# Attention row maxima: one transpose for both query tiles, a small ScalarE copy, and a GpSimd spread

**Trace summary.** How to read it: one execution, slowest core, us unless ns; L and a number is a source line. 1 busy time by engine, 2 the same in 40 slices (tenths; PEclk the granted TensorE clock), 3 DMA queues, 4 the chain that set the end, 5 groups by cost and what they waited for, 6 DMA issues and landing times.

```text
span 913.1 us, 19073 instructions
## 1 busy us (share of the span) xinstructions
PE 893.2 (98%) x6877; PEld 819.2 (90%) x6877; DVE 684.3 (75%) x1090; ACT 629.5 (69%) x1097; POOL 487.4 (53%) x330
## 2 busy tenths in 40 slices
PE   8999999999999999999999999999999999999997
PEld 7998888888887899999999999987789999899997
DVE  6457676668546578888888888986978888887754
ACT  5524434575435678888888889886678787887862
POOL 0220000135344897686877868773276667376663
PEclk9999999999999999999999999999999999999999
DMA  8565775777754898656556565556143343224221
GB/s 334 211 240 193 294 276 226 285 274 307 273 190 122 228 314 249 207 185 187 181 180 211 183 187 178 181 189 228 50 139 137 140 164 113 93 94 183 93 93 47
DMA packets 80792, 174.83 MB, mean 191 GB/s; under 512 B 7728, under 2 KB 57680, under 8 KB 78160
## 3 DMA queue, kind: packets, MB, share of 16 engines
q1 hardware_dynamic: 80016, 173.63, 55.1%
q10 hardware_dynamic: 704, 0.23, 0.1%
HBM read 161.51 MB, written 11.53 MB: 190 GB/s over the span
## 4 chain that ended last, share of the span: by engine, by line
PE 84%; DVE 6%; ACT 4%; DMA 3%; issue 2%; SPq 0%; DVEq 0%; POOL 0%; ACTq 0%
PE bank L51 21%; PE bank L53 20%; PE bank L52 20%; PE bank L1427 3%; PE bank L1456 3%; PE bank L1457 3%; PE bank L579 3%; PE bank L1861 2%; PE bank L2148 2%; PE bank L1472 2%; DMA ring<-in_L_xattn_Wq_dram 1%; PE bank L1439 1%; PE bank L337 1%; DVE runmax L2439 1%; PE bank L1107 1%
## 5 line engine op out<-in xcount | busy, mean ns | idle before, releaser
L1038 POOL TENSOR_TENSOR wl<-ring,wh 128x1024 fp32r<-128x1024 f32 x68 | 162.1, 2410 | 0.0
L51 PE MATMUL bank<-act_all,W_all 128*128 128x256 f32 (+1 forms) x512 | 153.6, 300 | 1.4 <-POOL W_all L2389 1.0
L51 PE MATMUL bank<-act_all,wh 128*128 128x256 f32 x512 | 146.0, 285 | 0.8 <-DVE qq L1667 0.8
L52 PE MATMUL bank<-act_all,wh 128*128 128x256 f32 x512 | 144.1, 281 | 0.0
L53 PE MATMUL bank<-act_all,wl 128*128 128x256 f32 x512 | 143.6, 281 | 0.0
L53 PE MATMUL bank<-act_all,W_all 128*128 128x256 f32 (+1 forms) x512 | 143.6, 280 | 0.0
L543 POOL TENSOR_TENSOR xa_WT_l<-ring,xa_WT_h 128x1024 fp32r<-128x1024 f32 x16 | 43.7, 2750 | 172.9 <-ACT xa_WT_h L538 163.1
L2389 POOL TENSOR_TENSOR W_all<-rnd,W_all 128x512 fp32r<-128x512 f32 x72 | 92.3, 1293 | 56.5 <-ACT W_all L2274 51.3
L1674 DVE TENSOR_TENSOR pl<-bank,ph 128x512 f16<-128x512 f32 x128 | 88.1, 688 | 42.2 <-ACT ph L1603 38.0
L1035 POOL CAST wh<-ring 128x1024 fp32r<-128x1024 f32 x68 | 69.2, 1047 | 66.9 <-PE bank L53 64.7
L51 PEld LDWEIGHTS bank<-act_all,W_all 128*128 128x128 f32 x512 | 96.6, 189 | 2.6 <-POOL W_all L2389 1.6
(11 more groups left out here) (279 smaller groups left out, 2605.9 us busy)
## 6 DMA issues: line engine op xcount, KB each, us to landing
ring<-in_ctx_dram SPq DMA_DIRECT2D x16, 2048.0 KB, 7.8
ring<-in_L_attn_Wq_rope_dram SPq DMA_DIRECT2D x32, 1024.0 KB, 6.5
ring<-in_L_ffn_W_dram SPq DMA_DIRECT2D x14, 2048.0 KB, 7.6
panel<-in_L_ffn_W_dram SPq DMA_DIRECT2D x48, 512.0 KB, 4.2
w1p<-in_L_ffn_W_dram SPq DMA_DIRECT2D x16, 512.0 KB, 4.2
ring<-in_L_xattn_Wq_dram SPq DMA_DIRECT2D x2, 2048.0 KB, 11.8
ring<-in_L_xattn_Wk_dram SPq DMA_DIRECT2D x2, 2048.0 KB, 7.8
ring<-in_L_attn_Wo_dram SPq DMA_DIRECT2D x4, 1024.0 KB, 5.6
```

Source lines behind the costliest of these rows:

```text
L51: pe.matmul(out, lh, rh, start=start, stop=False, skip_group_check=True)
L52: pe.matmul(out, lh, rl, start=False, stop=False, skip_group_check=True)
L1038: pool.tensor_tensor(half_of(l, i), half_of(r, i), f32(half_of(h, i)), ALU.subtract).then_inc(w_lo, 1)
```

**Timings so far.**

| what | value |
|---|---|
| time, median of 3 runs | 915.36 us |
| profiled execution, its own time / span | 915.0 us / 913.1 us |
| busy over the span: PE, DVE, ACT, POOL | 98%, 75%, 69%, 53% |
| 300 to 400 us: PE, DVE, ACT, POOL busy | 99.22, 75.28, 81.18, 80.62 us |
| 400 to 500 us: PE, DVE, ACT, POOL busy | 100.00, 86.52, 85.77, 76.47 us |
| 500 to 600 us: PE, DVE, ACT, POOL busy | 100.00, 87.93, 87.32, 78.44 us |
| PE waiting for DVE, 310 to 620 us | 1.8 us in all |
| granted TensorE clock | 1.00 in every stretch above |

**Computes.**

```python
q_c = (c_q @ Wq_up).reshape(b, s, N_HEADS, HEAD_DIM)      # HEAD_DIM 8
q_r = (x @ Wq_rope).reshape(b, s, N_HEADS, ROPE)          # ROPE 64
k_c = (c_kv @ Wk_up).reshape(b, s, N_HEADS, HEAD_DIM)
v_c = (c_kv @ Wv_up).reshape(b, s, N_HEADS, HEAD_DIM)
k_r = x @ Wk_rope
scores = (einsum('bqhd,bkhd->bhqk', q_c, k_c) + einsum('bqhd,bkd->bhqk', q_r, k_r)) / scale
attn = softmax(scores, axis=-1)
out = einsum('bhqk,bkhd->bqhd', attn, v_c)
```

**Patch.** The maxima of both query tiles lie in one 128 x 128 tile, 64 columns a buffer, the second query tile's 32 columns after the first's, so one transpose turns both (36 columns, 32 x 2 partitions apart in the bank). ScalarE copies the two results, 4 x 128 each, side by side into a small tile `mrow`, now between the exponentials and the high part of head 2. GpSimd spreads `mrow` fourfold into `qmix`, in each step between the two casts and the two subtractions of `split_w`. The tile takes the place of the one that held the rows of b1, three semaphores become one, and VectorE clears the tile once at the start of the heads.

```diff
--- before.py
+++ after.py
@@ -94,7 +94,8 @@
         ident = sb(top, "ident", [P, P])
         zero = sb(top, "zero", [P, HALF], F32R)
         bqc, bkc, b2c = (sb(top, n, [P, KT]) for n in ("bqc", "bkc", "b2c"))
-        b1rows = sb(top, "b1rows", [NF, P])
+        rows_of_b1 = sb(top, "rows_of_b1", [P, P])
+        b1rows = rows_of_b1[0:NF, :]
         b1c = sb(top, "b1c", [P, NF])
         stats = sb(top, "stats", [P, QT, 2, 6])
         mv = sb(top, "mv", [P, QT, 2])
...
@@ -979,7 +980,7 @@
             qrope, qmix = ([q[:, i, :, :] for q in qq] for i in range(2))
 
 
-            nmax = [sb(ml, f"nmax{i}", [P, QT, GROUP]) for i in range(2)]
+            nmax = [rows_of_b1[:, 64 * i:64 * (i + 1)].rearrange("p (t h) -> p t h", t=QT) for i in range(2)]
 
             def value_part(kt, half, i):
                 n = NHEADS // 2
@@ -1027,12 +1028,14 @@
             def half_of(tile, half):
                 return tile[:, 4 * half:4 * half + 4, :]
 
-            def split_w(pool, g):
+            def split_w(pool, g, between=None):
 
                 landed(pool, g % 2, USE_ROPE + g // 2)
                 h, l, r = wh[g % 2], wl[g % 2], rope_raw(g % 2)
                 for i in range(2):
                     pool.tensor_copy(half_of(h, i), half_of(r, i)).then_inc(w_hi, 1)
+                if between is not None:
+                    between()
                 for i in range(2):
                     pool.wait_ge(w_hi, g * 2 + i + 1)
                     pool.tensor_tensor(half_of(l, i), half_of(r, i), f32(half_of(h, i)), ALU.subtract).then_inc(w_lo, 1)
@@ -1188,6 +1191,7 @@
             q_ready, q_hi, q_cp, q_lo = sem("q_ready"), sem("q_hi"), sem("q_cp"), sem("q_lo")
             mix_ready = [sem(f"mix_ready{b}") for b in range(QBUF)]
             mx_ready, nm_ready, nt_ready, m_row = sem("mx_ready"), sem("nm_ready"), sem("nt_ready"), sem("m_row")
+            m_small = sem("m_small")
             st_ready, ex_ready, p_hi, p_lo = sem("st_ready"), sem("ex_ready"), sem("p_hi"), sem("p_lo")
             val_mid, val_ready, pv_ready = sem("val_mid"), sem("val_ready"), sem("pv_ready")
             o_staged, o_norm = sem("o_staged"), sem("o_norm")
@@ -1299,6 +1303,7 @@
                 for buffers, p in ((wh, "h"), (wl, "l")):
                     buffers.append(sb(hd, f"w{p}1", [P, KT, GC], F32R))
                 w1p = sb(hd, "w1p", [P, D])
+                mrow = sb(hd, "mrow", [P, T])
                 LATE = IN_Q + NCTX
                 ph, pl = ([sb(hd, f"p{n}{i}", [P, GROUP, QT, T], F16) for i in range(2)] for n in "hl")
                 pv_parts = [sb(hd, "pv_parts", [P, 4, T]), rows_q]
@@ -1434,10 +1439,9 @@
                             return
                         pe.wait_ge(nm_ready, (g + 1) * GROUP)
                         if g:
-                            pe.wait_ge(m_row, g)
-                        for t in range(QT):
-                            last = pe.transpose(bank[2][0:GROUP, t * P:(t + 1) * P], nmax[g % 2][:, t, :], ident[:, :])
-                        last.then_inc(nt_ready, 1)
+                            pe.wait_ge(m_small, g * QT)
+                        both = rows_of_b1[:, 64 * (g % 2):64 * (g % 2) + 32 + GROUP]
+                        pe.transpose(bank[2][0:32 + GROUP, 0:P], both, ident[:, :]).then_inc(nt_ready, 1)
 
                     def scores_k(g, h):
 
@@ -1496,7 +1500,7 @@
                             pe.wait_ge(q_lo, NG * GROUP)
                         elif first == 0:
                             pe.wait_ge(nm_ready, NG * GROUP)
-                            pe.wait_ge(m_row, NG)
+                            pe.wait_ge(m_small, NG * QT)
                         for s in range(first, end):
                             wo_product(s // 2, q, s % 2)
 
@@ -1580,9 +1584,11 @@
                         if not valid(g):
                             return
                         act.wait_ge(nt_ready, g + 1)
-                        act.activation(qmix[g % QBUF][96:100, :, :],
-                                       bank[2][0:GROUP, 0:T].unsqueeze(1).to_broadcast([GROUP, GROUP, T]), ACT.Copy,
-                                       bias=SHIFT / RSQRT).then_inc(m_row, 1)
+                        if g:
+                            act.wait_ge(m_row, g)
+                        for t in range(QT):
+                            act.activation(mrow[96:100, t * P:(t + 1) * P], bank[2][32 * t:32 * t + GROUP, 0:P],
+                                           ACT.Copy, bias=SHIFT / RSQRT).then_inc(m_small, 1)
 
                     def exps(g, h):
 
@@ -1622,6 +1628,8 @@
                         if g == NG - 2:
                             high_wo(4)
                         exps(g, 2)
+                        if g != NG - 2:
+                            max_rows(g + 1)
                         high_p(g, 2)
                         if g == NG - 2:
                             max_rows(g + 1)
@@ -1629,8 +1637,6 @@
                         high_p(g, 3)
                         if g == NG - 2:
                             high_wo(5)
-                        else:
-                            max_rows(g + 1)
                         if g in OT_AT:
                             ot_high(act, OT_AT[g])
                     for k in (6, 7):
@@ -1638,7 +1644,7 @@
                     store_outputs(act, NG - 1)
                     ot_high(act, 3)
                     load_outputs(act, NG - 1, range(2, GROUP))
-                    act.wait_ge(q1_chain, 2)
+                    act.wait_ge(q1_chain, 3)
                     act.wait_ge(w1_first, 16)
                     for j in range(2):
                         scale_w1(act, 0, j)
@@ -1679,6 +1685,7 @@
                         dve.tensor_reduce(am1[:, n:n + 1], w1p[:, :], axis=AX.X, op=ALU.max,
                                           apply_absolute_value=True).then_inc(w1_max, 1)
 
+                    link(dve.memset(rows_of_b1[:, :], 0.0))
                     for g in range(FIRST, NG):
                         maxima(g + 1, 0)
                         maxima(g + 1, 1)
@@ -1730,13 +1737,29 @@
                                 pool.wait_ge(val_mid, 2 * kt + h + 1)
                                 pool.tensor_tensor(value_part(kt, h, 2), r, value_part(kt, h, 1), ALU.subtract).then_inc(val_ready, 1)
 
+                    def spread_max(g):
+
+                        if not valid(g):
+                            return
+                        pool.wait_ge(m_small, (g + 1) * QT)
+                        pool.wait_ge(w_hi if weights(g + 3) else w_lo, min(g + 4, NW) * 2)
+                        if g == NG - 1:
+                            pool.wait_ge(o_norm, 6)
+                        if g >= QBUF:
+                            pool.wait_ge(st_ready, (g - QBUF + 1) * GROUP)
+                        pool.tensor_copy(qmix[g % QBUF][96:100, :, :],
+                                         mrow[96:100, :].unsqueeze(1).to_broadcast([GROUP, GROUP, T])).then_inc(m_row, 1)
+                        pool.wait_ge(m_row, g + 1)
+
                     for g in range(FIRST, NG):
                         if weights(g + 3):
                             if g + 3 >= 2:
                                 pool.wait_ge(q_ready, (g + 2) * 2)
                             else:
                                 pool.wait_ge(e_ready, 3)
-                            split_w(pool, g + 3)
+                            split_w(pool, g + 3, lambda: spread_max(g))
+                        else:
+                            spread_max(g)
                         if g == FIRST + 1:
                             values()
                         if g in ADD_AT:
```

More of the change, by code:

```diff
@@ L247, in build @@
             wk_hi, wk_dve, wk_pool = sem("wk_hi"), sem("wk_dve"), sem("wk_pool")
-            qbk_ready, b1_ready, a_misc, bk_split = sem("qbk_ready"), sem("b1_ready"), sem("a_misc"), sem("bk_split")
+            bias_ready, a_misc, bk_split = sem("bias_ready"), sem("a_misc"), sem("bk_split")
             YT = KT // 2
@@ L349, in first_turns @@
                         pe.wait_ge(tb_lo, 8)
-                        pe.transpose(bank[7][:, 0:NF], b1rows[:, :], ident[0:NF, 0:NF]).then_inc(b1_ready, 1)
+                        pe.transpose(bank[7][:, 0:NF], b1rows[:, :], ident[0:NF, 0:NF]).then_inc(bias_ready, 1)
                         landed(pe, 1, USE_WQ)
@@ L388, in query_tensor @@
                                    (act_h[1][:, r, :], act_l[1][:, r, :]), r == 0, r == KT - 1)
-                last.then_inc(qbk_ready, 1)
+                last.then_inc(bias_ready, 1)
                 def turn_context(k):
@@ L501, in query_vector @@
                 dve.tensor_tensor(bk_l[:, :], bkc[:, :], f32(bk_h[:, :]), ALU.subtract).then_inc(bk_split, 1)
-                dve.wait_ge(b1_ready, 1)
+                dve.wait_ge(bias_ready, 1)
                 dve.tensor_copy(b1c[:, :], bank[7][:, 0:NF]).then_inc(a_misc, 1)
@@ L513, in query_vector @@
                 low_wk(1)
-                dve.wait_ge(qbk_ready, 1)
```

(3 more changed lines are left out.)

**After the run.** New time over old: 1.0102, so slower.

The changed kernel takes 924.08 us (median of 6 runs, 923.05 to 926.02) against 915.21 us (median of 6, 913.44 to 917.78): 1.0102 times as long, 95% interval 1.0088 to 1.0117. It is slower by 8.9 us. Its profiled execution took 923.05 us with a span of 921.3 us, 8.2 us more than before.

The account below looks back on a forecast made before the run. The prediction took TensorE to bound the heads. From 915.4 us it took 3.4 for saved transposes and added 3.1 for step 0's wait and 4 for odd steps, giving 919; it predicted 918.8 us, between 912.5 and 924.

Parts of the forecast that it names:

- One transpose less saves 0.11 us a step, 3.4 in all: TensorE's stream in the heads: dropping one of two transposes per step saves 0.11 us, about 3.4 us over 31 or 32 steps.
- TensorE is busy throughout: Heads, 400 to 600 us: TensorE bounds them and hardly waits for another engine.
- The first step costs 3.1 us: Step 0: GpSimd, still catching up, spreads the maxima late; the first transposed scores wait once, about 3.1 us.
- ScalarE's two copies overdraw VectorE's margin, 0.25 us in 15 odd steps, 4 us: Odd steps: last high parts come 0.5 us later, overdrawing VectorE's margin by about 0.25 us in 15 steps, some 4 us.
- The sum: Whole kernel: 915.4 - 3.4 + 3.1 + 4 = 919 us, slightly slower.
- The chance of 0.55 for slower: Whole kernel: chance 0.55 of being slower by over 0.3%; within 0.3% had 0.33, faster 0.12.
- the two waits: TensorE's single step 0 wait for GpSimd's spread, about 3.1 us, and odd-step waits from VectorE's overdrawn margin, some 4 us.

**Why the prediction failed in its size.**

The main cause of the 8.9 us is that the change put late engines on TensorE's path, in three places: a single wait in the first step (4.2 us, by the kernel in which ScalarE spread the first two groups itself: 919.89 us), and ScalarE's delay in the middle steps together with VectorE's held operations near the end of the heads (4.7 us more, gone in the kernel that also made one ScalarE copy of the two and kept GpSimd's spread, and ScalarE's early copy, out of the last seven groups: 915.22 us). The saved transposes gave nothing back in that kernel. I forecast slower, at 918.8 us between 912.5 and 924; 924.08 lies just above. Point by point:

- **One transpose less saves 0.11 us a step, 3.4 in all: wrong.** The transpose did cost 0.11 us, but I had read "TensorE is busy throughout" as "TensorE alone bounds the step". In the kernel before, the first rotary product of the next group (L51) already started 0.16 us after the second of VectorE's low-query operations, which it needs (three take 1.32 us from 452.87, so the second ends near 453.75; L51 starts at 453.91). Behind a wait that is listed it starts 0.15 us after that operation, so it had next to no room. A second chain runs beside TensorE's own: from the transposed scores over two exponentials, two high parts and the query copies on ScalarE to a low part and the low queries on VectorE. It leaves TensorE ahead of the transpose and comes back behind it, and it is as long. In the kernel with one ScalarE copy and no spread in the first two and the last seven groups, a middle step with one transpose took 9.47 us, against 9.48 with two, and the product waited 0.08 us longer behind the scores. That the two chains are equal is read from the rows and from that time; no run shortened the second chain by itself. The rows of the kernel before:

```profile
452.87 1.32 DVE L1667 TENSOR_TENSOR qq<-bank,qq 64x256 fp32r<-64x256 f32 x3
```

```profile
453.79 0.28 PE L1457 MATMUL bank<-qq,kmix 100*128 100x256 f32 x1
453.91 0.34 PE L51 MATMUL bank<-act_all,wh 128*128 128x256 f32 x1
454.08 0.28 PE L52 MATMUL bank<-act_all,wh 128*128 128x256 f32 x1
```

- **The first step costs 3.1 us: the mechanism was right, the term too small.** GpSimd was late by its value subtractions, the scores waited for the spread and started 3.13 us later in the step, as priced, but the step grew by 4.65. What I left out is the clock: behind the wait of 2.61 us the granted clock was 0.50 for 3 us, and the slow matmuls cost 1.5 us more. When the value subtractions were moved behind the first split of the weights, the wait moved to the next step (14.59 us) and the time was 925.54.
- **ScalarE's two copies overdraw VectorE's margin, 0.25 us in 15 odd steps, 4 us: the mechanism was right, the steps were counted wrongly.** The copies delayed the last high parts by 0.56 us, where 0.5 was estimated. In eight steps the wait came where I had put it, behind a W1 maximum, and it was 0.24 to 0.27 us in seven of them; in five others, where VectorE also has a reciprocal, it came at the low queries instead. These thirteen steps grew by 0.31 to 0.40 us. But behind each of the eight the next step was about 0.19 us shorter: the wait had let ScalarE and VectorE come ahead, and the saved transpose (0.11 us) showed for once, with most of the rest from the first rotary products, which were no longer held (0.12 instead of 0.17 us from the first to the second). Over steps 1 to 26 the net was 2.65 us. One ScalarE copy of 0.27 us instead of two took the long middle steps away (921.79 us, though its first step was worse), and moving ScalarE's old 1.02 us copy to the new place in the kernel before cost 13.4 us by itself (928.22 us).
- **Not foreseen, so put at nothing: the last four steps, 2.73 us.** The sum has no term for GpSimd's subtractions coming later. The spread moved them back, into the stretch where VectorE reads two inputs from SBUF for the low parts of the outputs. That operation took 0.42 us with GpSimd idle, 1.01 to 1.48 before the change and 1.51 to 2.65 after it, and ended 0.28 us after GpSimd's subtraction (591.99 against 591.71). The Trainium skill, "SBUF — State Buffer", section "SBUF: two separate sides", says that a VectorE instruction with two SBUF inputs and a GpSimd instruction that reads SBUF share one pair of ports, which whoever starts first holds for its whole instruction. The trace agrees: here GpSimd's subtraction began at 589.31 and VectorE's operation, 0.03 us later, took 2.65 us; in the kernel in which ScalarE spread the first two groups VectorE began first, at 584.74, and took 0.41, and GpSimd's subtraction from 584.77 took 2.65 instead of 2.40. That longest operation is not what made the steps long, since they took 40.40 us in that kernel against 40.25; in both, the other three took 1.5 us, and TensorE waits behind those. With ScalarE's two copies made one, the four steps kept their length (40.18 us), so halving ScalarE's delay won nothing there. No run took away the late subtractions alone: without the spread and ScalarE's early copy in the last seven groups the four steps took 37.59 us, against 37.52 before.

The chance of 0.55 for slower came from the two waits, and both were real. The sum left out the slow clock (1.5) and the held operations (2.7) and took off a gain that was not there (3.4). That the time came out only just above the range is luck: the middle steps cost 2.65 us net instead of 4 (what the transposes gave back in eight of them is in it), and the end of the kernel, which no step of the forecast touches, was 2.17 us shorter in the profiled execution.

**What to carry to other kernels.**

An engine that is busy all the time need not be the only bound: before counting on work removed from it, look at how long after its releaser the next instruction starts, for a second chain of equal length swallows the gain and only the new delays remain. When a small job is hung between the halves of another engine's work, price three things apart: the step in which that engine is latest, which engine's order the job delays, and what its other work, moved back, will run into. And look behind a wait on TensorE as well: here one of 2.61 us cost 1.5 us more in slow matmuls.

**What the runs showed of the hardware.**

- A wait of 2.61 us on TensorE was followed by 3 us at a granted clock of 0.50, in which matmuls of 256 columns followed each other at 0.21 instead of 0.12 us. Behind a wait of 3.49 us in another kernel (one ScalarE copy of the maxima) the clock was 0.50 from 330 to 334 us.
- One ScalarE copy of 36 partitions x 128 took 0.27 us, like one of 4 x 128 (267 ns): the further 32 partitions took no time that the trace shows, and turning two copies into one saved 0.29 us of ScalarE's time per step.
- GpSimd took 1.04 us for 4 partitions x 1024 and 1.04 on average for a cast of 128 x 1024, so there, too, the four partitions were as dear as all.
- A 128 x 256 subtraction on VectorE from two SBUF inputs took 0.42 us alone and up to 2.65 beside GpSimd's subtractions; where it began 0.03 us ahead of one, it took 0.41, and the subtraction 2.65 instead of 2.40.
